# A third engine for the first normalisation: GpSimd applies it to the middle 1024 of 4096 columns

## The diff under test

VectorE and ScalarE write 1536 columns each; GpSimd writes columns 1536 to 2559, from the same input buffer into the same normalised buffer, with a semaphore p_n1 of its own. Transpose group 1 (columns 1024 to 2047) and, through the order of TensorE, groups 2 and 3 wait for GpSimd too, as does the reload of the input buffer. GpSimd's own program puts these operations between its first weight issues: the issue of weight chunk 0 now stands behind the norm of chunk 5, those of weight chunks 1 to 3 behind chunk 6, the later ones behind chunk 7.

```diff
--- before.py
+++ after.py
@@ -20,6 +20,8 @@
 JN = 16
 NS = 256
 HALF = 2048
+LN_V = 1536
+LN_P = 2560
 NCORES = 8
 CK = 8
 CW = CK * NS
@@ -137,6 +139,7 @@
         v_gate = sem("v_gate")
         v_zt = sem("v_zt")
         v_y = sem("v_y")
+        p_n1 = sem("p_n1")
         a_sd1 = sem("a_sd1")
         a_n1 = sem("a_n1")
         a_tev = sem("a_tev")
@@ -191,6 +194,7 @@
                 for h in range(2):
                     if c >= 4:
                         e.wait_ge(a_n1 if h else v_a1, c - 3)
+                        e.wait_ge(p_n1, c - 3)
                     e.dma_start(out=xin(c)[:, h * HALF:(h + 1) * HALF],
                                 in_=i_x[c * 128:(c + 1) * 128, h * HALF:(h + 1) * HALF]
                                 ).then_inc(d_x[(c % 4) * 2 + h], 16)
@@ -270,9 +274,24 @@
                             in_=i_bb[:, j * NS:(j + 1) * NS]).then_inc(d_bb[b], 16)
 
             e.dma_start(out=brow[0:1, :], in_=i_bias[0:1, :]).then_inc(d_bias, 16)
-            for c in range(4):
-                e.wait_ge(d_x[5 if c == 0 else 7], 32)
+            def ln1_part(c):
+                b = c % 4
+                e.wait_ge(v_r1, 2 * c + 2)
+                if c >= 2:
+                    e.wait_ge(t_tr, 4 * (c - 1))
+                e.tensor_scalar(out=xh1(c)[:, LN_V:LN_P], in0=xin(c)[:, LN_V:LN_P], scalar1=bnmv[:, 2 * b:2 * b + 1],
+                                scalar2=rq1[:, 2 * b:2 * b + 1], op0=ALU.subtract,
+                                op1=ALU.mult).then_inc(p_n1, 1)
+
+            for c in range(6):
+                ln1_part(c)
+            e.wait_ge(d_x[5], 32)
+            load_w(0, 0)
+            ln1_part(6)
+            for c in range(1, 4):
+                e.wait_ge(d_x[7], 32)
                 load_w(0, c)
+            ln1_part(7)
             e.wait_ge(t_bias, 8)
             for c in range(2):
                 load_w(1, c)
@@ -386,7 +405,9 @@
 
             def transposes1(c):
                 e.wait_ge(v_a1, c + 1)
-                transposes(c, xh1(c), (0, 1))
+                transposes(c, xh1(c), (0,))
+                e.wait_ge(p_n1, c + 1)
+                transposes(c, xh1(c), (1,))
                 e.wait_ge(a_n1, c + 1)
                 transposes(c, xh1(c), (2, 3))
 
@@ -464,7 +485,7 @@
                                        in1=rq1[:, 2 * b:2 * b + 1], op0=ALU.mult, op1=ALU.mult).then_inc(v_r1, 1)
                 if c >= 2:
                     e.wait_ge(t_tr, 4 * (c - 1))
-                e.tensor_scalar(out=xh1(c)[:, 0:HALF], in0=xin(c)[:, 0:HALF], scalar1=bnmv[:, 2 * b:2 * b + 1],
+                e.tensor_scalar(out=xh1(c)[:, 0:LN_V], in0=xin(c)[:, 0:LN_V], scalar1=bnmv[:, 2 * b:2 * b + 1],
                                 scalar2=rq1[:, 2 * b:2 * b + 1], op0=ALU.subtract,
                                 op1=ALU.mult).then_inc(v_a1, 1)
 
@@ -622,6 +643,7 @@
             mask_apply(0)
             mask_apply(1)
             e.wait_ge(a_n1, TC)
+            e.wait_ge(p_n1, TC)
             e.tensor_copy(out=mo[:, 7 * 4096:8 * 4096], in_=bwide).then_inc(v_bias, 1)
             e.wait_ge(v_bias, 1)
             for j in range(HEAD - 1):
@@ -795,7 +817,7 @@
                 e.wait_ge(v_r1, 2 * c + 2)
                 if c >= 2:
                     e.wait_ge(t_tr, 4 * (c - 1))
-                e.activation(xh1(c)[:, HALF:D], xin(c)[:, HALF:D], AF.Identity, bias=rq1[:, 2 * b + 1:2 * b + 2],
+                e.activation(xh1(c)[:, LN_P:D], xin(c)[:, LN_P:D], AF.Identity, bias=rq1[:, 2 * b + 1:2 * b + 2],
                              scale=rq1[:, 2 * b:2 * b + 1]).then_inc(a_n1, 1)
                 tev(c, c, (0, 1))
                 if c + 1 < TC:
```

## The computation

```python
def _layernorm(x, axis=-1, eps=1e-5):
    m = jnp.mean(x, axis=axis, keepdims=True)
    v = jnp.var(x, axis=axis, keepdims=True)
    return (x - m) / jnp.sqrt(v + eps)
def attn(data, mask, weight, bias):          # weight 4096 x 4096, mask in 32 x 32 blocks
    ...
    bm = mask.reshape(Nb, BH, Kb, BW).sum(axis=(1, 3)) > 0
    wb = weight.reshape(Nb, BH, Kb, BW) * bm[:, None, :, None].astype(weight.dtype)
    w = wb.reshape(N, K)
    out = jnp.einsum('bsk,nk->bsn', data, w) + bias
    return out
...
x = x + _layernorm(attn(_layernorm(x), ...))
x = x + _layernorm(ffn(_layernorm(x), ...))  # x @ W_up.T plus a LoRA term picked by a top-1 gate
```

## Baseline

| what | value |
|---|---|
| median of 3 runs | 1067.32 us (1066.76 to 1068.29) |
| profiled execution | 1063.0 us, span 1061.5 us (slowest core) |
| busy share PE / DVE / ACT / POOL | 92% / 43% / 30% / 8% |
| share of the chain that ended last | PE 81%, DMA 10%, DVE 5% |
| idle of the main matmuls (L322 from wr) | 22.6 us, of it 15.5 us released by DMA wr<-bu |
| VectorE apply (L467) | 8 x 1359 ns |
| ScalarE apply (L798) | 8 x 2097 ns |
| read from HBM, written | 252.86 MB, 33.55 MB |

### Profiler output for the unedited kernel

One profiled execution on the slowest core, in us unless ns is written; L12 is line 12 of the kernel. 1 busy time (PEld: TensorE's weight loads), 2 busy tenths in 40 slices (PEclk: granted clock), 3 DMA queues, 4 the chain that ended last, 5 costly groups with the idle time before them and its releaser, 6 DMA issues.

```text
span 1061.5 us, 22809 instructions; the slowest of 8 cores (1052.9 to 1061.5 us)
## 1 busy us (share of the span) xinstructions
PE 978.8 (92%) x9168; PEld 865.1 (82%) x9168; DVE 461.6 (43%) x777; ACT 322.5 (30%) x928; POOL 87.6 (8%) x166
## 2 busy tenths in 40 slices
PE   2569999998999999999984999899999999999995
PEld 1458888887888888888873888688888888888884
DVE  6986666668666666665664560000000000004434
ACT  4871111111111111111454673122222222225554
POOL 0021000000000000000010001100000101010000
PEclk9999999999999999999996999999999999999998
DMA  8999999999999999998899862974433349758996
GB/s 271 324 271 254 252 254 242 245 241 249 272 244 231 226 231 228 231 237 200 194 274 292 278 234 37 165 121 69 65 67 68 66 71 158 164 88 268 327 331 258
DMA packets 41080, 220.22 MB, mean 207 GB/s; under 512 B 5248, under 2 KB 5776, under 8 KB 22800
## 3 DMA queue, kind: packets, MB, share of 16 engines
q0 software_dynamic: 21680, 84.46, 44.8%
q1 hardware_dynamic: 16704, 117.51, 33.4%
q10 hardware_dynamic: 2592, 16.78, 3.8%
HBM read 252.86 MB, written 33.55 MB: 270 GB/s over the span
## 4 chain that ended last, share of the span: by engine, by line
PE 81%; DMA 10%; DVE 5%; issue 2%; ACT 1%; POOL 0%; DVEq 0%; SPq 0%; ACTq 0%; POOLq 0%
PE pm L322 78%; DMA wr<-bu 5%; DVE bnst L452 3%; DMA stage<-mw 2%; PE pt L308 2%; DMA mo<-x 1%; PE pm L384 1%; DMA stage<-xmid 1%; DVE psj L476 1%; PE pk L359 0%; DMA y<-stage 0%; ACT fm L733 0%; DVE stage L603 0%; DVE wr L467 0%; POOL wr L247 0%
## 5 line engine op out<-in xcount | busy, mean ns | idle before, releaser
L322 PE MATMUL pm<-wr,fm 128*128 128x256 bf16 x7936 | 894.1, 274 | 22.6 <-DMA wr<-bu 15.5
L322 PEld LDWEIGHTS pm<-wr,fm 128*128 128x128 bf16 x7936 | 772.4, 98 | 118.5 <-issue 26.4
L740 ACT ACTIVATE junk<-mo 128x256 bf16<-128x256 bf16 x128 | 53.4, 417 | 374.9 <-DVE mo L496 374.7
L476 DVE TENSOR_REDUCE psj<-stage 128x64 bf16<-128x2048 int32 x64 | 146.0, 2281 | 4.4 <-DMA stage<-mw 3.7
L583 DVE TENSOR_REDUCE st<-acc 128x2 f32<-128x32 f32 x8 | 1.5, 186 | 324.7 <-ACT junk L767 324.7
L761 ACT ACTIVATE mo<-pm 128x256 bf16<-128x256 f32 x128 | 49.0, 383 | 277.3 <-PE pm L384 277.3
L496 DVE SCALAR_TENSOR_TENSOR mo<-pm,mo 128x256 bf16<-128x256 f32 x128 | 54.2, 424 | 132.1 <-PE pm L322 132.0
L490 DVE TENSOR_TENSOR wr<-wr,bm 128x1024 int32<-128x1024 int32 x64 | 78.4, 1225 | 6.7
L247 POOL DMA_DIRECT2D wr<-bu x60 | 33.1, 568 | 440.3 <-PE pm L384 359.5
L247 POOL DMA_DIRECT2D wr<-bw x64 | 34.6, 557 | 411.8 <-PE pm L322 312.9
L733 ACT COPY fm<-pt 128x1024 bf16<-128x1024 bf16 x64 | 61.6, 1017 | 4.7 <-PE pt L308 3.8
(11 more groups left out here) (69 smaller groups left out, 334.7 us busy)
## 6 DMA issues: line engine op xcount, KB each, us to landing
stage<-mw SPq DMA_DIRECT2D x64, 1024.0 KB, 13.5
wr<-bw POOLq DMA_DIRECT2D x64, 512.0 KB, 24.7
wr<-bu POOLq DMA_DIRECT2D x60, 512.0 KB, 12.5
mo<-x SPq DMA_DIRECT2D x16, 1024.0 KB, 16.2
stage<-x SPq DMA_DIRECT2D x16, 1024.0 KB, 10.4
xmid<-stage ACTq DMA_DIRECT2D x16, 1024.0 KB, 11.5
stage<-xmid POOLq DMA_DIRECT2D x8, 1024.0 KB, 13.9
fm<-xmid POOLq DMA_DIRECT2D x8, 1024.0 KB, 13.6
```

The costliest lines, as they stand in the source:

```text
L322: ins = e.matmul(bank[:, 0:NS], fm[:, i * 4096 + k * 128:i * 4096 + (k + 1) * 128], slot(4 * t + c)[:, u * NS:(u + 1) * NS], start=(k == 0 ...
L476: e.tensor_reduce(out=psj[:, (q % 4) * 64:(q % 4 + 1) * 64], in_=mslot(q).rearrange("p (g w) -> p g w", w=32), axis=AX.X, op=ALU.add).then ...
L740: e.activation(junk[:, :], moblk(j, i), AF.Square, accum_out=accq(j, i)).then_inc(a_q, 1)
```

## Forecast, written ahead of the run

VectorE was taken to pace the first norm, with 2.7 us to gain; full DMA and a weight-load wait were to leave about 0.5 us. Predicted 1066.8 us, range 1062.5 to 1071.5.

## On the chip

New time over old: 1.0061, so slower.

| kernel | median | runs | ratio to the kernel before |
|---|---|---|---|
| before | 1067.8 us | 1066.76 to 1068.49 | |
| changed | 1074.88 us | 1072.43 to 1076.18 | 1.0061, 95% interval 1.0047 to 1.0074 |

The ratio of the two medians, 1.0066, lies inside this interval.

A forecast was written before the change was run, and what follows sets the result against it.

The forecast's parts named there:

- writes its 1024 columns before transpose group 1 asks for them, some 3 us behind the statistics. I expect that it does.: First norm: GpSimd finishes its columns before transpose group 1 needs them, the condition for gaining 2.7 us of VectorE over eight chunks.
- VectorE's gain, 0.34 us a chunk: First norm: a quarter of each 1.35 us VectorE apply is taken away, 2.7 us over eight chunks.
- An earlier norm meets data that has not landed.: First norm: DMA engines already full, share 1.01, so the first main matmul comes only about 1 us earlier than 74.28 us.
- A head start of TensorE runs into that wait and mostly ends there.: After the masked product: the 40.55 us weight load from 537 us absorbs most of a head start, leaving about 0.5 us.
- The strongest way to the other side: First norm: slow GpSimd, 0.6 us more on each of eight chunks, weight-issue delay unabsorbed, 1072 us; slower chance 0.27.
- Its two other parts: GpSimd holds VectorE up by sharing its way to memory; its applies move the weight issues of 59.28 later by 4 us.

## Afterwards

### Why the prediction was wrong

I forecast no change (1066.8 us); the kernel takes 1074.88 us, a ratio of 1.0061 (1.0047 to 1.0074).

**Main cause.** GpSimd needs 4.45 us for its 1024 columns, and ScalarE's program puts the copy of the transpose group that needs them ahead of the square root that VectorE needs for the next chunk. So the slow slice entered the loop that paces the first norm: 7.77 us a chunk in place of 6.80. By the last apply this adds up to 7.55 us, 2.35 of them in the last step, and the wait for the last slice adds 1.70, so the main matmuls start 9.25 us later (83.53 against 74.28), and most of that reaches the end. Moving nothing but the square root ahead of that copy, with GpSimd's slice as slow as ever, brings the spacing to 6.54 us and the time back to that of before (1.0007, 0.999 to 1.0023); a slice of 512 columns (2.88 us) does so as well (0.9997, 0.9983 to 1.001).

**GpSimd "writes its 1024 columns before transpose group 1 asks for them, some 3 us behind the statistics. I expect that it does."** This step failed. No row of the kernel before had a GpSimd arithmetic operation, and the forecast gave the slice no duration; it is 4.45 us, it ended 2.4 us after TensorE was ready for group 1, and the transposes waited 21.1 us for it in all. The second half of the error is that I asked only who reads the slice, not what stands behind that reader in the same engine's order. The Trainium skill, "GPSIMD Engine Reference", section "Performance versus the Vector engine", gives 4497 ns for a two-input addition of 2048 f32 columns. An estimate by that page is 2.2 us for 1024; the measured 4.45 us is twice that, so here the measurement decides. The page's estimate would have misled in the same direction: a slice of 2.88 us, longer than 2.2, was short enough to cost nothing.

**VectorE's gain, 0.34 us a chunk.** The mechanism held, the size was smaller: the apply fell from 1.35 to 1.08 us. With the loop opened by the moved square root the spacing fell by 0.26 us and the last apply came 1.58 us earlier; but then the main matmuls wait for the last slice, and start at 74.8 us against 74.0.

**"An earlier norm meets data that has not landed."** In the run with the moved square root, with the applies every 6.54 us, VectorE waited for no input chunk between 20 and 66 us, so the input did not hold the earlier norm. The weights, whose issues stand behind the slices, did come late there: the mask step waited 2.0 to 3.6 us for them.

**"A head start of TensorE runs into that wait and mostly ends there."** By the same step I expected the wait for a weight load between the products to take in part of a delay. In the changed kernel it took in little. GpSimd issues that load when TensorE's main matmuls have come far enough (it waits 27.9 us for them in both kernels), so it is issued 8.7 us later and takes 41.63 us in place of 40.55; TensorE's idle time behind such loads is 16.7 us where it was 15.5 on the slowest core, and 13.8 where it was 14.0 in the median of the eight cores. A wait whose transfer is issued by the same work that was delayed moved with it here. With VectorE given extra statistics and GpSimd left alone, a start 5.7 us later cost 0.31% and one 11.2 us later 0.82%: as an estimate from these ratios about 60 to 80% of a delay of the start reaches the end, and the changed kernel (9.5 us and 0.61%, 0.56% in a second measurement) lies between. In the second measurement of the changed kernel and in the two runs with extra statistics the median idle time behind these loads was 11.1, 12.2 and 12.9 us, so 1 to 3 us of a delay may have been taken in there; single cores of one run lie between 8.1 and 16.7, so this is not shown. I took the DMA share of 0.98 to 1.01 for a fixed limit. The share is 1.00 in the changed kernel's first norm at 331 GB/s, 0.99 at 156 GB/s at its end (70 to 80 us) and 0.97 in the masked product at 234 GB/s: it tells that transfers are under way, not that they could go no faster.

**"The strongest way to the other side": GpSimd slow, 0.6 us more a chunk, 1072 us.** A slow GpSimd was the right suspect, with a chance of 0.27 for a slower kernel, but the way through ScalarE's order was not named, and the 0.6 us came from no row; the spacing rose by 0.97 us. Its two other parts count for little. VectorE's operations were not slowed (statistics 674 ns in both kernels, the apply 1.08 us for three quarters of the columns). The Trainium skill, "GPSIMD Engine Reference", section "Specifications", says that GpSimd shares its memory interfaces with VectorE, with contention for some kinds of VectorE instructions; no run here shows VectorE losing by it. GpSimd lost: beside VectorE's apply its slices took 4.43 to 4.47 us, and on the two cores where, in the run with the moved square root, the last slice began after the apply had ended, 3.78 us. The weight issues, held back as a change of their own, cost 0.13% (-0.01 to 0.26%).

What stays open: how much of a later start reaches the end (the intervals of the four measurements allow 22 to 95%) and what takes in the rest, and whether an earlier start would be worth as much. No run here started the main matmuls clearly earlier.

### What to carry to other kernels

Work that is given to an idle engine has to be traced through the order of every engine that reads it: what matters is not only the reader, but the next operation behind the reader, and whether it closes a loop of waits with the engine that was to be relieved. The wait for a transfer took in little or nothing of the delay in the changed kernel, because the delayed work itself led to its issue, so look for what issues a transfer before counting its wait as slack. A slow engine's slice should be sized from a measured duration, and its last piece has nothing to hide behind at the end of the stage (1.70 us here).

### What the runs showed of the hardware

A GpSimd apply with two scalars per partition, f32 to bf16, took 4.45 us for 1024 columns and 2.88 us for 512. Both began beside VectorE's apply of the same chunk. Counted from the end of that apply they took 3.65 and 1.95 us, which is 3.3 ns a column beside about 0.25 us; begun after that apply had ended, 1024 columns took 3.78 us in place of 4.45. VectorE's apply took 1.08, 1.21 and 1.35 us for 1536, 1792 and 2048 columns, 0.53 ns a column, the first two beside a GpSimd slice. Column for column GpSimd was about six times slower, which I had not expected.

A DMA busy share near 1 went with very different rates in one kernel: 331, 156 and 234 GB/s at shares of 1.00, 0.99 and 0.97.
